# A four-layer fused block on one core: 16-head scores as 32-row tiles, keys and values projected in earlier stages, one loop over 16 samples

## The chip, the cores and the metric

One core of a Trainium2 chip. The metric is device time in microseconds (us) of the whole program, one launch. The program computes 16 samples of 128 tokens with 256 channels, all kept in on-chip memory from stage to stage.

## The reference

Four layers, each a gated mixer and a gated feed-forward part on `x` (16, 128, 256), every part behind a layer norm and added back. Cut to the parts that the change touches:

```python
x = x + tanh(g_xattn[0]) * wkv(layernorm(x), ctx)              # stage 1
x = x + tanh(g_ffn[0])   * quantised_mlp(layernorm(x))         # stage 2
x = x + tanh(g_xattn[1]) * long_conv(ctx, ctx, layernorm(x))   # stage 3
x = x + tanh(g_ffn[1])   * L1_ffn(layernorm(x))    # 8 experts, top 2, float32
x = x + tanh(g_xattn[2]) * L2_xattn(layernorm(x), ctx, ctx)    # 8 heads
x = x + tanh(g_ffn[2])   * L2_ffn(layernorm(x))    # 8 experts, top 2, bf16, and a shared one
x = x + tanh(g_xattn[3]) * L3_xattn(layernorm(x), ctx, mask)   # 16 heads
x = x + tanh(g_ffn[3])   * mlp(layernorm(x))

def L3_xattn(x, cond, mask):                   # head width D = 16
    q = w8a8(x, wq, bq)                        # rows and weights rounded to 255 levels
    k = cond @ wk.T + bk
    v = cond @ wv.T + bv
    scores = einsum('bhnd,bhld->bhnl', q, k) / 4 + mask[:, None]
    o = softmax(scores) @ v                    # per head
    return w8a8(o, wo, bo)
```

## The kernel before

The kernel is one hand-written program for the five engines, with semaphores by hand. A stage has one function for each engine (`m1_tensor`, `m2_vector`, `attn3_scalar`, and so on), and an engine goes through its functions one after the other, so the order in which the code is written is the order in which each engine and each DMA queue works. `prime` gives a semaphore a first count, which is why waits have a `+ 1` or `+ 2`.

**First mixture (L1_ffn).** After routing, POOL scatters every token's row, as a bf16 high part beside a low part, to the DRAM tensor `slots`, sorted by expert (L1034). The loop then takes 39 blocks of 128 slots (`NB1`). For block j, `m1_sync` loads the rows into `m4_blk[j % 2]` (L1167); `turn_rows` (L1105) turns them on PE by 4 transposes into bank 0; `gathered` (L974), a copy on DVE, brings them to `m4_xg[j % 3]`; `up` (L1119) makes the hidden layer in 12 passes of 512 columns; `hidden` (DVE) and ACT form the activation; `turn_hidden` (L1131) transposes it; and `down` (L1141) multiplies it by the second weight matrix. On PE the order in one turn of the loop is up(j), turn_rows(j + 2), down(j - 2), turn_hidden(j - 1). The SP queue carries the row loads and, between them, the loads and stores of the keys of the next stage (`a2_keys_load`, `a2_keys_out`).

**Attention of 8 heads (L2_xattn).** `attn2_tensor` works on two tiles of the array, one on the rows from 0 and one on those from 64: scores are products of 48 rows (L1507), and shifted scores products of 51 rows (L1528). Its first score waits for `query_halves`, which SP writes to DRAM and reads back. ACT begins the stage with copies of the values.

**Second mixture (L2_ffn).** In the head, `routed_tensor` transposes the normalised x (L250) and makes the router's logits with products of 8 columns (L290). DVE's `m2_route` chooses two experts a token, with one exponential on ACT between (L1706), PE turns the weights of the choice (L1723, 16 transposes), and ACT copies them to `comb2T`. The loop has 4 groups of 512 tokens with 13 parts each: four 512-column products and a spreading one (L1736, L1739) into banks 0 to 5 by turns, a tanh on ACT, and two operations on DVE (L1685, L1689). A part's banks are free when DVE has done the part two back. The down products (L1758, L1761) of a group stand between the parts of the next.

**Attention of 16 heads (L3_xattn).** The prologue stands at the head of `attn3_*`. DVE rounds the weights to levels (from L1886 to L1909). PE multiplies the context by the key weights (L2113) and the value weights (L2126), and ACT evicts the keys to `a3_kT`. DVE normalises x, quantises all four groups of four samples, and adds the value bias. PE turns the quantised rows. Then come two loops of 8 samples (`NT3`), four groups of four heads to a sample:

- `project` (L2144), `turn_queries` (L2151): queries of sample q + 2, made, scaled on ACT, transposed in float32.
- ACT writes them to `a3_qm`, masked so that each of 4 variants holds 1 head of every 32 rows. DVE's `queries` (L1962) copies the four 32-row slices of `a3_qm` into `a3_qz`, 128 rows high and zero elsewhere:

```python
last = nc.vector.tensor_copy(a3_qz[q % 2][32 * j:32 * j + 32, j * 2 * C:(j + 1) * 2 * C],
                             a3_qm[q % 2][32 * j:32 * j + 32, :])
```

- POOL's `keys` (L1854) copies the sample's keys to `a3_k`.
- `scores` (L2163): 4 products of 128 rows and 128 columns for a group of four heads, into bank j.
- DVE's `masked` adds the mask (L1951) and takes the row maximum (L1954); POOL subtracts it (L1869); ACT takes the exponential; PE transposes (L2172); ACT copies (L2081); PE multiplies by the values (L2184), which have 17 columns, the last of ones.
- DVE's `output` (L1971 to L1980) divides and quantises, PE turns (L2195) and multiplies by the output weights (L2202), DVE's `scaled` (L1986) scales, and POOL adds to x (L1860).

On PE a step k is scores(k + 4), turn(k), values(k - 1), and one of project, turn_queries, turn_output and output. Scores of group k + 4 wait for DVE to have masked group k, whose bank they take. All operands of scores, transposes and value products are float32.

The feed-forward part that follows is not changed but for the place of its load, `f3_sync`.

## Time and profile before

| what | value |
| --- | --- |
| median of 3 runs | 1451.61 us (1447.92 to 1454.25) |
| profiled execution, device time | 1453.68 us |
| its span in the profile | 1451.8 us |
| its mean granted TensorE clock | 0.771 of 2.4 GHz |
| PE busy | 956.2 us (66%), 7044 instructions |
| DVE busy | 992.5 us (68%), 1969 instructions |
| ACT busy | 500.5 us (34%), 945 instructions |
| POOL busy | 655.1 us (45%), 671 instructions |
| chain that ended last | PE 39%, DVE 37%, POOL 9%, issue 7%, DMA 3%, ACT 3% |

How to read it: a time of the profile is counted from the start of its span, and the device time is 1.9 us more than the span. Busy shares are means over stages that are limited by different engines; a stage's own limit is read from its own stretch. "Issue" is time in which an engine waited for nothing that the profile shows. PEclk is the share of full clock granted to TensorE, and a matmul's length in a row depends on it. Approximate stretches: first two layers to 457, blocks of the first mixture 457 to 641, gathers 641 to 675, 8-head attention 675 to 905, head of the second mixture 905 to 943 and its loop to 1085, prologue of the 16-head attention to 1138, its two loops 1137.9 to 1236.8 to 1335.6, and the last part to the end.

### The profile page before, as it was taken

To read this page: it belongs to the slowest core of one execution; us is meant where nothing else is said; L and a number is where in the kernel's file an instruction comes from. 1 tells how busy PE (TensorE), PEld (TensorE's weight loads), DVE (VectorE), ACT (ScalarE), POOL (GpSimd) and SP (SyncE) were. 2 spreads that over 40 slices of the span, in tenths; PEclk is the share of its full clock that TensorE was granted. 3 is DMA by queue.
4 is the path that set the end of the run, shared out by engine and by line. 5 is a ranking of instruction groups with operands and counts; after the bars stand their busy time and mean duration, and the time that the engine had idled before them with its cause. 6 is when DMAs were issued, how large, how long until landed. Compare 5 with 4: busy or idle time off the path is not lost.

```text
span 1451.8 us, 20376 instructions
## 1 busy us (share of the span) xinstructions
PE 956.2 (66%) x7044; PEld 651.4 (45%) x7044; DVE 992.5 (68%) x1969; ACT 500.5 (34%) x945; POOL 655.1 (45%) x671
## 2 busy tenths in 40 slices
PE   1301365887603999950266666689977798896798
PEld 1100134665502666630133334624444698785355
DVE  6999887999522666638688885555556797796532
ACT  2310342000201444440266667122213464564421
POOL 3841533876353333337467777300002453453643
PEclk9555678999556999985555555589998898897799
DMA  9230020110022344445411110200000000000000
GB/s 360 86 101 0 30 58 0 51 48 4 1 76 95 107 144 145 145 148 159 101 36 32 33 35 12 107 0 1 1 0 0 1 2 1 1 1 1 1 30 30
DMA packets 53683, 79.29 MB, mean 55 GB/s; under 512 B 6096, under 2 KB 40144, under 8 KB 53072
## 3 DMA queue, kind: packets, MB, share of 16 engines
q1 hardware_dynamic: 44464, 62.32, 13.5%
q0 software_dynamic: 3504, 10.56, 2.5%
q10 hardware_dynamic: 5616, 5.11, 1.0%
q8 instruction: 60, 0.98, 0.3%
q14 instruction: 39, 0.32, 0.1%
HBM read 56.08 MB, written 24.05 MB: 55 GB/s over the span
## 4 chain that ended last, share of the span: by engine, by line
PE 39%; DVE 37%; POOL 9%; issue 7%; DMA 3%; ACT 3%; SPq 1%; DVEq 0%; ACTq 0%; POOLq 0%
PE bank L1119 7%; DVE work L1375 5%; PE bank L2347 4%; PE bank L1141 3%; PE bank L1736 3%; POOL work L679 2%; POOL expert_rows L1034 2%; DVE work L1951 2%; PE bank L250 2%; PE bank L1745 2%; DVE work L421 2%; DVE stats L209 2%; PE bank L290 2%; DVE work L558 2%; DVE work L560 2%
## 5 line engine op out<-in xcount | busy, mean ns | idle before, releaser
L1039 POOL TENSOR_TENSOR wq<-stg,wq 128x512 bf16<-128x512 f32 x39 | 60.1, 1541 | 128.5 <-ACT wq L1087 128.5
L1119 PE MATMUL bank<-work,stg 128*128 x468 | 108.6, 382 | 0.7 <-issue 0.7
L1375 DVE TENSOR_REDUCE work<-bank 128x2 f32<-128x512 f32 x128 | 82.0, 682 | 39.4 <-PE bank L1507 39.4
L1312 POOL TENSOR_TENSOR xn<-work,xn 128x512 bf16<-128x512 f32 x64 | 80.2, 1275 | 38.7 <-ACT xn L1494 38.7
L1485 ACT ACTIVATE work<-bank 128x512 f32<-128x512 f32 x128 | 69.3, 594 | 79.5 <-PE bank L1528 79.4
L237 POOL TENSOR_TENSOR rstd<-veps,nhalf 128x4 f32<-128x4 f32 x32 | 33.2, 1080 | 133.9 <-DVE veps L228 123.5
L974 DVE COPY stg<-bank 128x512 bf16<-128x512 bf16 x39 | 16.6, 425 | 107.6 <-PE bank L1105 107.6
L1869 POOL TENSOR_TENSOR work<-work,a_c 128x512 f32<-128x512 f32 x64 | 65.8, 1042 | 45.4 <-DVE a_c L1954 45.1
L679 POOL TENSOR_TENSOR work<-ctxT 128x256 f32<-128x256 f32 x128 | 74.8, 612 | 25.3 <-PE bank L770 25.1
L1507 PE MATMUL bank<-work 48*128 48x256 bf16 x256 | 39.0, 403 | 63.8 <-DMA work<-query_halves 33.7
L250 PE MATMUL bank<-ident,xn 128*128 128x128 f32 x160 | 35.4, 405 | 67.9 <-DVE xn L240 67.9
L2184 PE MATMUL bank<-work 128*128 128x17 f32 x512 | 67.9, 266 | 13.0 <-ACT work L2081 13.0
L1685 DVE SCALAR_TENSOR_TENSOR work<-work,bank 128x512 f32<-128x512 f32 x52 | 35.7, 686 | 57.9 <-ACT work L1715 57.9
L2184 PEld LDWEIGHTS bank<-work 128*128 128x128 f32 x512 | 67.5, 205 | 16.5 <-ACT work L2081 16.3
L1839 POOL MEMSET work<- 128x2048 f32 x2 | 3.5, 1804 | 157.1 <-DVE x L1655 157.1
L2163 PE MATMUL bank<-work 128*128 128x128 f32 x512 | 70.3, 285 | 0.0
L2347 PE MATMUL bank<-work 128*128 128x512 bf16 x288 | 65.1, 388 | 6.1 <-POOL work L2277 4.7
L720 DVE TENSOR_REDUCE wq<-work 128x64 f32<-128x512 f32 x64 | 68.3, 1072 | 0.0
L1119 PEld LDWEIGHTS bank<-work,stg 128*128 128x128 bf16 x468 | 44.5, 98 | 47.9 <-issue 2.7
L1715 ACT ACTIVATE work<-bank 128x512 f32<-128x512 f32 x52 | 31.1, 597 | 100.4 <-PE bank L1739 74.8
L2163 PEld LDWEIGHTS bank<-work 128*128 128x128 f32 x512 | 64.0, 198 | 1.0 <-DVE work L1962 0.7
L250 PEld LDWEIGHTS bank<-ident,xn 128*128 128x128 f32 x160 | 30.8, 217 | 71.4 <-DVE xn L240 71.3
(325 smaller groups left out, 2757.3 us busy)
## 6 DMA issues: line engine op xcount, KB each, us to landing
stg<-in_experts SPq DMA_DIRECT2D x24, 512.0 KB, 3.6
xT<-in_keys SPq DMA_DIRECT2D x16, 512.0 KB, 4.1
expert_rows<-work SPq DMA_DIRECT2D x1, 4992.0 KB, 32.0
xT<-expert_rows SPq DMA_DIRECT2D x39, 128.0 KB, 2.0
expert_outs<-xn ACTq DMA_DIRECT2D x39, 128.0 KB, 1.8
key_halves<-xT SPq DMA_DIRECT2D x16, 256.0 KB, 4.3
work<-key_halves SPq DMA_DIRECT2D x16, 256.0 KB, 5.4
query_halves<-work SPq DMA_DIRECT2D x48, 64.0 KB
```

Of the source, the lines that this page charges most:

```text
L250: last = nc.tensor.transpose(out[2 * p + c][:, b * P:(b + 1) * P], src(p, b, c), idt)
L679: last = nc.gpsimd.tensor_tensor(conv_kv[h % 2][:, c * KV:(c + 1) * KV].rearrange("p (b i j) -> p b i j", i=HD1, j=HD1), k.unsqueeze(3).to ...
L720: nc.vector.tensor_reduce(conv_s[p].rearrange("p (a s) -> p a s", s=S)[:, :, (h - 1) * HD1:h * HD1], conv_z[(h - 1) % 3].rearrange("p (a i ...
L1039: nc.gpsimd.tensor_tensor(h[:, I1:2 * I1], m4_a[j % 2], h[:, 0:I1], ALU.subtract).then_inc(m4_lo, 1)
L1119: last = nc.tensor.matmul(bank[1 + 2 * (j % 2) + u][:, :], m4_xg[j % 3][:, (a * CK + c) * P:(a * CK + c + 1) * P], w[:, o:o + I1], start=c ...
L1312: nc.gpsimd.tensor_tensor(p[:, 2 * C:4 * C], a2_p[n % 4], p[:, 0:2 * C], ALU.subtract).then_inc(a2_lo, 1)
L1375: nc.vector.tensor_reduce(a2_nmax[b % 2][:, 2 * h:2 * h + 2], bank[n % 2][:, :].rearrange("p (q l) -> p q l", q=2), AX.X, ALU.max, negate= ...
L1485: nc.scalar.activation(a2_p[n % 4], bank[2 + hh][:, :], ACT.Exp).then_inc(a2_exp, 1)
L1869: nc.gpsimd.tensor_tensor(pv, pv, m.unsqueeze(2).to_broadcast([P, 4, S]), ALU.subtract).then_inc(a3["sub"], 1)
L2163: last = nc.tensor.matmul(bank[j][:, n * S:(n + 1) * S], a3_qz[q % 2][:, (4 * j + n) * S:(4 * j + n + 1) * S], a3_k[q % 2][:, o * S:(o + 1 ...
L2184: last = nc.tensor.matmul(bank[6][:, h * A3V:(h + 1) * A3V], a3_pT[k % 2][:, n * P:(n + 1) * P], a3_va[:, ds(((i * NT3 + q) * H3 + h) * A3 ...
L2347: last = nc.tensor.matmul(bank[n % 4][:, :], f3_w(layer, w)[:, o:o + P], rhs, start=k == 0, stop=k == len(steps) - 1)
```

## The change

In words, stage by stage:

1. **Mixture rows.** `turn_rows` and `gathered` go. SP loads each block with a transposing DMA (`dma_start_transpose`) from `slots` straight into `m4_xg[j % 3]`, once `up(j - 3)` has been issued and done.
2. **Keys of the 16-head attention.** Their weights are loaded after the last block of the first mixture, at the head of `attn2_sync`, ahead of the key and query loads. `a3_keys_tensor` and `a3_keys_scalar` stand at the head of `attn2_tensor` and behind ACT's value copies in `attn2_scalar`. The keys now stay in `wb`.
3. **Values.** `a3_values_tensor(n)`, for pairs n of samples, stands in `m2_tensor`: pairs 0 to 2 ahead of the transposes of x, 3 to 7 between the router's products and the turn of the weights of the choice, which now also waits for all pairs to be evicted. The bias is a product of one row of ones, and ACT evicts. ACT's pairs 0 to 4 stand ahead of its exponential, 5 to 7 behind it.
4. **Weights.** Their preparation on DVE stands behind part 4 of group 1 in the loop of the second mixture, ACT's rounding behind part 6. The loads of the value, the query/output and the last part's weights are asked for when the 8-head values are done, the mask's when the second mixture is.
5. **Prologue.** Only group 0 of x is quantised and turned ahead of the loop. Groups 1 to 3 are normalised, ranged and quantised by DVE in the steps j = 1, 2, 3 of samples 0, 4 and 8, and their rows go to the DRAM tensor `xq3` and come back by four transposing DMAs each; `project` of samples 4, 8 and 12 waits for them.
6. **Loop.** One loop of 16 samples. The copies of `queries` and `keys`, `a3_qz` and `a3_k`, go: scores read 32 rows of `a3_qm` and of `a3_kT` at row 32j, for groups j and j + 1 in turn, 8 products at a time, at every second step.

The diff, cut to its core:

```diff
         def m1_tensor(pe):
...
             def up(j):
-                pe.wait_ge(m4_xgr, j + 1)
+                pe.wait_ge(m4_blk_in[j % 3], 16 * (j // 3 + 1))
...
             for j in range(NB1 + 2):
                 if j < NB1:
                     weights[j] = up(j)
-                if j + 2 < NB1:
-                    turn_rows(j + 2)
                 if j >= 2:
                     down(j - 2, weights.pop(j - 2))
...
         def m1_sync(sp):
             def rows_in(j):
-                if j >= 2:
-                    sp.wait_ge(m4_xt, j - 1)
-                sp.dma_start(m4_blk[j % 2], dram["slots"][j * P:(j + 1) * P, :]).then_inc(m4_blk_in[j % 2], 16)
+                if j >= 3:
+                    sp.wait_ge(m4_up, j - 2)
+                sp.dma_start_transpose(m4_xg[j % 3].rearrange("p (q r) -> p q r", r=P),
+                                       dram["slots"][j * P:(j + 1) * P, :]).then_inc(m4_blk_in[j % 3], 16)
...
         def attn2_tensor(pe):
+            a3_keys_tensor(pe)
...
+        def a3_key_load(sp):
+            sp.wait_ge(m4_down, NB1)
+            sp.dma_start(a3_wk, dram["w3_kT"]).then_inc(load["k3"], 16)
+
+        def a3_keys_tensor(pe):
+            pe.wait_ge(load["k3"], 16)
+            for k in range(CK * NG):
+                o, g = k % 2, k // 2
+                if k >= 4:
+                    pe.wait_ge(a3["kr"], k - 3)
+                for c in range(CK):
+                    last = nc.tensor.matmul(bank[k % 4][:, :], a3_wk[:, c * C + o * P:c * C + (o + 1) * P],
+                                            ctxT[:, c * B * S + g * GT:c * B * S + (g + 1) * GT], start=c == 0,
+                                            stop=c == CK - 1)
+                last.then_inc(a3["kk"], 1)
+            pe.wait_ge(a3["kr"], CK * NG)
...
         def m2_vector(dve):
...
+                        if m == 4 and g == 1:
+                            a3_weights_vector(dve)
...
         def m2_scalar(act):
             norm_scalar(act, 6)
+            for n in range(5):
+                a3_values_scalar(act, n)
             act.wait_ge(m2_routed, 1)
             nc.scalar.activation(r6[3], r6[0], ACT.Exp, scale=-1.0).then_inc(m2_gated, 1)
+            for n in range(5, 8):
+                a3_values_scalar(act, n)
...
         def m2_tensor(pe):
             prime(pe, m2_down)
+            for n in range(3):
+                a3_values_tensor(pe, n)
             routed_tensor(pe, 6, 1, bank[6]).then_inc(m2_scored, 1)
+            for n in range(3, 8):
+                a3_values_tensor(pe, n)
             pe.wait_ge(m2_routed, 2)
+            pe.wait_ge(a3["vr"], 8)
...
+            for b in (2 * n, 2 * n + 1):
+                for c in range(CK):
+                    nc.tensor.matmul(bank[A3_VBANK[n]][:, (b % 2) * C:(b % 2 + 1) * C],
+                                     ctxT[:, c * B * S + b * S:c * B * S + (b + 1) * S], a3_wv[:, c * C:(c + 1) * C],
+                                     start=c == 0, stop=False)
+                last = nc.tensor.matmul(bank[A3_VBANK[n]][:, (b % 2) * C:(b % 2 + 1) * C], ones[0:1, :],
+                                        row("bv")[0:1, :], start=False, stop=True)
+            last.then_inc(a3["v"], 1)
...
+        def attn3_sync(sp):
+            sp.wait_ge(a2_pv, B * H2)
+            sp.dma_start(a3_wv, dram["w3_vT"]).then_inc(load["v3"], 16)
+            sp.dma_start(a3_w, dram["w3_qo"]).then_inc(load["wb"], 16)
+            f3_sync(sp)
+            sp.wait_ge(x_done[6], X_DONES[6])
...
+            for g in range(1, NG):
+                sp.wait_ge(a3["xb"], g + 2)
+                sp.dma_start(dram["xq3"][g].rearrange("b s c -> s b c"),
+                             xq3_b[g % 2].rearrange("p (b c) -> p b c", c=C)).then_inc(a3["xout"], 16)
+                sp.wait_ge(a3["xout"], 16 * g)
+                if g > 1:
+                    sp.wait_ge(a3["xin"], 64 * (g - 1))
+                for b in range(GB):
+                    at = (g * GB + b) * S
+                    sp.dma_start_transpose(xqT.rearrange("p (c s) -> p c s", c=CK)[:, :, at:at + S],
+                                           dram["xq3"][g, b]).then_inc(a3["xin"], 16)
...
+            def scores(k):
+                q = k // 4
+                if k % 4 == 0:
+                    pe.wait_ge(a3["qm"], q + 2)
+                pe.wait_ge(a3["sm"], free_at(0, KT3, k + 1, 4) + 1)
+                for n in range(4):
+                    for j in (k % 4, k % 4 + 1):
+                        o = n // 2
+                        at = slice(32 * j, 32 * j + 32)
+                        last = nc.tensor.matmul(bank[j][:, n * S:(n + 1) * S],
+                                                a3_qm[q % 2][at, n * S:(n + 1) * S],
+                                                a3_kT[at, o * B * S + q * S:o * B * S + (q + 1) * S], start=True,
+                                                stop=True)
+                        if n == 3:
+                            last.then_inc(a3["s"], 1)
```

**How it moves the order.** PE at the head of the second mixture, before: after the last transposes of the 8-head stage (L1555) come the transposes of x (L250), the router's products (L290) and the turn of the weights of the choice (L1723).

```order
2855 L1555 MATMUL bank<-ident,work 128x128 x2
2856 L250 MATMUL bank<-ident,xn 128x128 x16
2857 L290 MATMUL bank<-routers,xT 128x8 x8
2858 L250 MATMUL bank<-ident,xn 128x128 x8
2859 L290 MATMUL bank<-routers,xT 128x8 x8
2860 L250 MATMUL bank<-ident,xn 128x128 x8
2861 L290 MATMUL bank<-routers,xT 128x8 x16
2862 L1723 MATMUL bank<-identb,work 8x128 x16
```

The same place in the change, from the third of three value pairs (L1841 the products with `stg`, the value weights; L1844 the bias) to the first of the five pairs that stand behind the router:

```order
2829 L1841 MATMUL bank<-stg,ctxT 128x256 x2
2830 L1844 MATMUL bank<-rows,ones 128x256
2831 L250 MATMUL bank<-ident,xn 128x128 x16
2832 L290 MATMUL bank<-routers,xT 128x8 x8
2833 L250 MATMUL bank<-ident,xn 128x128 x8
2834 L290 MATMUL bank<-routers,xT 128x8 x8
2835 L250 MATMUL bank<-ident,xn 128x128 x8
2836 L290 MATMUL bank<-routers,xT 128x8 x16
2837 L1841 MATMUL bank<-stg,ctxT 128x256 x2
2838 L1844 MATMUL bank<-rows,ones 128x256
```

Six such couples of rows stand ahead of L250 and ten behind L290, and only then comes the turn, now L1714.

PE in the 16-head loop before, three steps (`bank` is PSUM, `work` and `wq` operands in on-chip memory):

```order
3075 L2163 MATMUL bank<-work 128x128 x4
3076 L2172 MATMUL bank<-ident,work 128x128 x4
3077 L2184 MATMUL bank<-work 128x17 x4
3078 L2202 MATMUL bank<-wq,work 128x256 x2
3079 L2163 MATMUL bank<-work 128x128 x4
3080 L2172 MATMUL bank<-ident,work 128x128 x4
3081 L2184 MATMUL bank<-work 128x17 x4
3082 L2144 MATMUL bank<-wq,xT 128x256 x2
3083 L2163 MATMUL bank<-work 128x128 x4
```

And in the change, one double step and the start of the next (L2169 are the scores, L2180 the transposes, L2192 the value products, L2149 and L2156 the queries):

```order
3042 L2169 MATMUL bank<-wb,work 128x128 x8
3043 L2180 MATMUL bank<-ident,work 128x128 x4
3044 L2192 MATMUL bank<-work 128x17 x4
3045 L2149 MATMUL bank<-wq,xT 128x256 x2
3046 L2180 MATMUL bank<-ident,work 128x128 x4
3047 L2192 MATMUL bank<-work 128x17 x4
3048 L2156 MATMUL bank<-ident,work 128x128 x2
3049 L2169 MATMUL bank<-wb,work 128x128 x8
3050 L2180 MATMUL bank<-ident,work 128x128 x4
3051 L2192 MATMUL bank<-work 128x17 x4
```

Scores of two groups now stand together at every second step; nothing else changes places.

DVE in the loop of the second mixture in the change, at the end of part 4 of group 1 (L1663 and L1667 are the two operations of a part) and the start of what is put in:

```order
896 L1667 TENSOR_TENSOR work<-work,bank 128x512
897 L1859 TENSOR_REDUCE a_c<-stg 128x4
898 L1860 TENSOR_SCALAR a_c<-a_c 128x4
899 L1861 RECIPROCAL a_c<-a_c 128x4
900 L1863 TENSOR_SCALAR stg<-stg,a_c 128x256 x4
901 L1865 TENSOR_SCALAR stg<-stg 128x1024
902 L1869 TENSOR_REDUCE a_c<-ident 128x1
903 L1873 TENSOR_SCALAR a_c<-a_c 128x1
904 L1875 TENSOR_SCALAR a_c<-cols,a_c 128x1
```

and its end, with part 5 behind it:

```order
912 L1877 TENSOR_SCALAR wq<-rows,gates 128x256
913 L1878 MEMSET work 128x256
914 L1880 TENSOR_SCALAR stg<-ident,a_c,gates 128x128 x2
915 L1663 SCALAR_TENSOR_TENSOR work<-work,bank 128x512
916 L1667 TENSOR_TENSOR work<-work,bank 128x512
```

The seven operations left out between the two pieces are small ones like the last three of the first; part 5 follows the whole of it.

## Rows read from the trace of the kernel before

**Rows 1.** The page, 40 slices: granted TensorE clock, tenths of full speed.

```profile
PEclk9555678999556999985555555589998898897799
```

**Rows 2.** Windows: PE, PEld, DVE, ACT, POOL busy (count), PEclk, DMA share, GB/s.

```profile
911.00:933.00 22.00, 20.59 (x96) 20.10 (x96) 10.24 (x19) 4.35 (x8) 9.24 (x11) 0.50 0.32 110
...
1152.00:1220.00 68.00, 63.31 (x577) 61.99 (x577) 64.11 (x130) 45.00 (x98) 35.09 (x42) 1.00 0.01 2
1224.00:1232.00 8.00, 7.79 (x42) 7.62 (x41) 0.99 (x3) 2.41 (x6) 0.72 (x1) 0.52 0.01 2
675.00:905.00 230.00, 130.98 (x2092) 75.92 (x2090) 175.77 (x377) 134.92 (x272) 160.28 (x144) 0.50 0.19 49
```

**Rows 3.** Timeline, 480 to 494: start, length, engine, line, operation [idle, releaser].

```profile
482.47 0.39 PE L1105 MATMUL bank<-identb,xT 128*128 128x128 bf16 x4
...
487.04 0.39 PE L1105 MATMUL bank<-identb,xT 128*128 128x128 bf16 x4
...
487.26 1.47 PE L1141 MATMUL bank<-work,wq 128*128 x12
```

**Rows 4.** Timeline, 1180 to 1204: two samples of the 16-head loop.

```profile
1186.77 1.78 DVE L1962 COPY work<-work 32x512 f32<-32x512 f32 x4
...
1197.22 1.78 DVE L1962 COPY work<-work 32x512 f32<-32x512 f32 x4
```

**Rows 5.** Chain that ended last, 440 to 470: start, length, what.

```profile
450.88 4.03 DMA xT<-expert_rows
...
457.25 3.98 PE bank L1119 x12
```

**Rows 6.** Timeline, 1086 to 1142: prologue of the 16-head attention.

```profile
1086.13 1.22 DVE L1886 TENSOR_REDUCE a_c<-wb 128x4 f32<-128x1024 f32 x1 [0.53 <-DVE x L1655]
...
1094.42 0.27 DVE L1909 MEMSET work<- 128x256 f32 x1 [0.31 <-DVE wq L1908]
...
1115.22 3.67 PE L2126 MATMUL bank<-wb,ctxT 128*128 128x256 f32 x16
...
1137.89 0.61 PE L2144 MATMUL bank<-wq,xT 128*128 128x256 bf16 x2 [1.18 <-ACT xT L2036]
```

**Rows 7.** Timeline, 670 to 676: first scores of 8 heads.

```profile
674.49 0.61 PE L1507 MATMUL bank<-work 48*128 48x256 bf16 x4 [33.71 <-DMA work<-query_halves]
```

**Rows 8.** DMA issues: KB each, us from issue to landing.

```profile
work<-key_halves SPq DMA_DIRECT2D x16, 256.0 KB, 5.4
...
work<-in_s_gate SPq DMA_DIRECT2D x1, 256.0 KB, 3.9
...
wb<-in_mask SPq DMA_DIRECT2D x1, 0.5 KB, 10.4
```

**Rows 9.** Timeline, 905 to 965: head of the second mixture.

```profile
911.60 1.97 PE L250 MATMUL bank<-ident,xn 128*128 128x128 f32 x8 [5.10 <-DVE xn L240]
...
926.00 6.83 PE L290 MATMUL bank<-routers,xT 128*128 128x8 f32 x32
...
940.02 1.87 PE L1723 MATMUL bank<-identb,work 128*8 128x128 bf16 x16 [7.18 <-DVE work L1650]
```

**Rows 10.** Timeline, 960 to 1002: loop of the second mixture.

```profile
987.30 0.69 DVE L1689 TENSOR_TENSOR work<-work,bank 128x512 bf16<-128x512 f32 x1
...
990.49 1.04 PE L1736 MATMUL bank<-work 128*128 128x512 bf16 x4
```

**Rows 11.** Chain that ended last, 1137 to 1240: TensorE work in the 16-head loop.

```profile
1143.26 3.27 PE bank L2163 x16
...
1225.74 1.52 PE bank L2184 x8
...
1227.47 0.85 PE bank L2172 x4
...
1229.85 0.43 PE bank L2202 x2
```

**Rows 12.** Timeline, 760 to 772: weight loads of tiles, 8 heads.

```profile
763.61 0.13 PEld L1528 LDWEIGHTS bank<-work 51*128 51x128 bf16 x4
```

More of the change, by code:

```diff
@@ L1574, in attn2_sync @@
         def attn2_sync(sp):
+            a3_key_load(sp)
             a2_keys_in(sp)
@@ new lines, in whole @@
+            def whole(g):
+                act.wait_ge(a3["xr"], g + 1)
+                if g >= 3:
+                    act.wait_ge(a3["xout"], 16 * (g - 2))
+                nc.scalar.activation(xq3_b[g % 2], xq3_f[g % 2], ACT.Copy, bias=-MAGIC).then_inc(a3["xb"], 1)
+            whole(0)
+            act.wait_ge(tr_ready, TR_AT[7] + 2)
+            for c in range(CK):
+                last = nc.scalar.activation(xqT[:, c * B * S:c * B * S + GT], bank[c][:, 0:256].bitcast(BF16), ACT.Copy)
+            last.then_inc(xT_ready, 1)
@@ new lines, in attn3_tensor @@
+            for q in range(2):
+                project(q)
+                turn_queries(q)
+            for k in range(0, 4, 2):
+                scores(k)
+            for k in range(KT3):
+                q, j = k // 4, k % 4
+                if k % 2 == 0 and k + 4 < KT3:
+                    scores(k + 4)
+                turn(k)
+                if k:
+                    values(k - 1)
+                if j == 0 and q + 2 < B:
+                    project(q + 2)
+                if j == 1 and q + 2 < B:
+                    turn_queries(q + 2)
+                if j == 2 and q >= 1:
+                    turn_output(q - 1)
+                if j == 3 and q >= 1:
+                    output(q - 1)
```

622 lines of the change are left out of this document (265 added, 357 removed).

## The prediction, made before the changed kernel ran

> **What bounds the kernel now.** I read the clock in the page's 40 slices first [rows 1], then the busy windows of the stages [rows 2], then the timeline of each place that the change touches. The program is a row of stages, each waiting for the last sample of the one before, so what a stage's own bound gains or loses is gained or lost in the total. Of the stages that change, the mixture's block loop (457 to 641) gives TensorE (PE) a block each 4.57 us with no gap between its groups [rows 3]. The attention of 8 heads (675 to 905) has PE busy for 131 of 230 us, at a granted clock of 0.50 (1.2 GHz) throughout; the head of the second mixture (911 to 943) is a chain on PE, also at 0.50 [rows 2]. The attention of 16 heads has a prologue (1086 to 1138) of VectorE (DVE) and PE work in turn, then two loops of 8 samples, each sample 10.45 us (from 1186.77 to 1197.22) [rows 4]. In them DVE is the tightest, with 64.1 of 68 us busy, and PE is close behind, with 63.3 at 1.00 (2.4 GHz) [rows 2].
>
> Most hangs on what PE did while its clock was low [rows 2]. From 911 to 933 it was busy for 20.6 of 22 us, with transposes and 8-column products, at 0.50. From 1224 to 1232, with the last scores over, it was busy for 7.8 of 8 us with transposes and 17-column products, and the clock had fallen to 0.52. The 8-head stage multiplies tiles of 48 and 51 rows and stayed at 0.50 for 230 us. In the 16-head loop, where the clock is 1.00, scores over all 128 rows stand between the transposes. The change takes just these away.
>
> **The change part by part.**
> *Mixture rows turned by their load.* PE loses 4 transposes a block, 0.22 us of its 4.57 (from 487.04 to 487.26) [rows 3]: 37 blocks, 8.1 us. Ahead of the first block a load took 4.03 us, and 2.3 passed from its end to the first product [rows 5]; the two turns and copies in that go, but a turning load may land later than a plain one, so I take 1 us. DVE's copy lies beside PE's work. The load is now released by the product three blocks back, on SP's queue, which also carries the keys' transfers; two whole blocks, 8.7 us, stand against the 4.03. Sum -9; bounds -10.4 and, with the load as the bound, +32 (third rival).
> *Keys beside the gathers.* 32 passes of 512 columns are four times a group of 16 passes of 256, 3.67 us at full clock [rows 6]: 15 us, or 29 at half; and 8 evictions on ScalarE (ACT). PE is idle for 33.7 us before its first score at 674.5 [rows 7]. The load asked for at 641 lands 4 us later, and with half clock for the first part the products end by 665: nothing. Without that cover they would cost their 15 to 29 us. One more DMA ahead of the 16 key loads costs an issue of 0.4 us in the same gap.
> *Values in the head of the second mixture.* The values of four samples were 16 passes, 3.67 us at 1.00 [rows 6]. A pair now takes 12, 4 of them for the bias, which keep PE as long: 2.75 us at 1.00, 5.5 at the 0.50 of this stage. Three pairs stand ahead of the first transpose, five ahead of the weights' turn, L1723. The values' weights are asked for at 905 and land 3.9 later [rows 8], so three pairs end at 909 + 16.5 = 925.5, and the first transpose, at 911.6, moves by 13.9. From there to the router's last product stay 21.2 us (911.6 to 932.8), so 946.8; five pairs more end at 974.3. L1723 began at 940.0 [rows 9]: +34. DVE's routing can't use the gap: ACT does the fifth pair before the exponential that DVE waits for. It ends at 965 all the same, ahead of PE. Bounds +17, with the clock at 1.00, and +36.
> *Weights of the attention in the loop of the second mixture.* DVE's work from 1086.13 to 1094.69, 8.6 us [rows 6], now stands behind group 1's fifth block, which ended at 988.0. PE has work until 990.5; the product that began there waits for DVE's sixth block, now at 998 [rows 10]: 7.6 us, and a little for the clock after such a gap, +9. Bounds +5 and +12.
> *Prologue.* What is left from the last x of the mixture to the first projection: statistics 2.8, root 1.1, normalisation 1.4, range 1.7, levels 1.9, rounding 1.1, transposes and copies 2.2: from 1086.1 to 1098.5, where it was 1137.9 [rows 6]: -39.4. The mask's load, 10.4 us [rows 8], now starts at 1085.7 and is there at 1096, ahead of the first score at 1104. Groups 1 to 3 move into the loop, some 6 us of DVE each; their rows go out and back by DMA with a sample's time to do it in. Bounds -41 and -36.
> *One loop, scores in 32-row tiles.* DVE loses its four copies, 1.78 us a sample [rows 4], and comes to 8.6; POOL loses its key copies. PE keeps its 32 score passes a sample, but of 32 rows, on two tiles in turn. In the 8-head stage, at the same half clock, four 256-column products on two tiles take 0.61 us, where two on all rows take 0.43 [rows 7, 11], and their four weight loads together 0.13 [rows 12]: tiles run beside each other, so I halve the scores' time. But the loop starts at 0.50, and by the reading above nothing in it raises that. At 0.50 a group costs 1.52 for its values and 0.85 for its transposes, a projection 0.43, twice a sample, and the sample's other transposes 0.6 [rows 11]: 4 x 2.37 + 1.5 = 11.0. Sixteen score passes took 3.27 us at 0.50 [rows 11], so 32 would take 6.5; halved 3.3, and 0.3 for going between tilings: 14.6, above DVE's 8.6 and ACT's 6.9 (45 of 68 us in 6.5 samples) [rows 2], so PE is the bound and covers the groups' DVE work. The loop: 16 x 14.6 + 13 for start and drain (a loop has 15.2 now: 98.9 less 8 x 10.46) = 247, where it is 197.7 (1137.9 to 1335.6): +49. Bounds: -27 at full clock (16 x 8.6, 15.2, and 18 for the groups), +101 if the tiles' loads go one by one.
>
> Sum: -9 + 34 + 9 - 39.4 + 49 = +43.6. The profiled execution took 1453.7 us (its span 1451.8), 2.1 above the median of the runs shown: 1497.3 - 2.1 = **1495 us**. The forecast's own range is 1475 to 1515.
>
> **The rivals.**
> *The clock comes up in the loop.* Then PE needs 7.8 a sample, DVE is the bound at 8.6, and the term is -27 for +49: 1419 us, faster. For it: before the change the clock was up by 1152, 9 us after the first scores [rows 2, 11], and scores of four groups back to back still open the loop. It decides as soon as tiled scores hold the clock as full ones do. Against it: the 230 us of the 8-head stage. The Trainium skill (TensorE: Matmul & The Clock Gate, "Why this matters for your kernels") says that keeping TensorE busy without a break gets it the full clock; by that rule the loop would run at it and come to the 1419 us. By that rule the stretch from 911 to 933 would not have stayed at 0.50.
> *The tiles' weight loads go one by one.* If two tiles can't load together, scores stay at 6.5 a sample: +52, 1547 us. The 0.13 us above speaks against it, but those are bf16.
> *The turning load becomes the mixture's bound.* It decides from 4.35 us a block. At 5.4, what a plain load of twice the bytes takes on that queue [rows 8], 39 blocks cost 0.83 each more than now: +32 for -9, 1536 us. The Trainium skill (VectorE: DVE Perf Modes, "The three transpose paths") gives 1309 ns for turning 128x128 by DMA; four of them are 5.24 us, an estimate by that page, and the term would be +26.
> *The clock rises in the value products.* Eight passes of their twelve are wide and over all rows. Then some 15 us of the +34 go: 1480 us.
>
> **How the numbers follow.** Forecast 0.48; clock up in the loop 0.19; loads one by one 0.13; turning load 0.08; clock up in the values 0.12. The range leaves out the first rival and ends just beyond the slowest: 1450 to 1550. A measurement of this kernel can tell some 0.5%, 7 us, from no change. Faster by more than that: the first rival and a little of the others' tails, 0.21; within it 0.04; slower 0.75.
>
> **What would show it.** Right: a clock of 0.50 through the 16-head loop, PE busy nearly all the time there and DVE for some 60%, 14.6 us a sample; no transposes of rows in the mixture; the turn of the second mixture's weights near 965 (974.3 less 9); one PE gap of some 7 us in its loop; a prologue near 12 us. Wrong: a clock of 1.00 in the loop with periods below 10 (first rival); 3.3 us rather than 1.6 for two groups' scores (second); PE waiting for DMA in every mixture block (third); value pairs of 2.7 us (fourth). PE waits at the projections of samples 4, 8 and 12 would show that the rows' way out and back, priced at nothing, is too slow.

## The result and the profile after

The changed kernel takes 1509.15 us, the median of 4 runs (1502.27 to 1510.8), and the kernel before 1450.03 us (4 runs, 1447.92 to 1454.25). The ratio is 1.0391, with a 95% interval from 1.0354 to 1.0427: slower by 59 us between the medians, inside the range forecast and 14 us above the predicted 1495. The profiled execution of the changed kernel took 1510.8 us, with a span of 1509.0.

The granted clock in the page's 40 slices, to be held against [rows 1]. A slice is now 37.7 us, so the 16-head loop is slices 31 to 37:

```profile
PEclk9555678998559999965555555598995555555699
```

It stands at 5 tenths all through the loop, where it stood at 8 and 9 before. The windows (columns as in [rows 2]: PE, PEld, DVE, ACT, POOL busy, PEclk, DMA share, GB/s) of the 8-head stage, the value products in the mixture's head, the 16-head loop and the last part:

```profile
680.00:905.00 225.00, 133.58 (x2086) 78.35 (x2085) 166.55 (x368) 134.88 (x272) 153.60 (x138) 0.50 0.19 49
904.00:919.00 15.00, 15.00 (x30) 7.86 (x28) 5.24 (x10) 0.00 (x0) 1.67 (x2) 0.50 0.19 79
...
1160.00:1370.00 210.00, 210.00 (x1199) 192.82 (x1198) 124.73 (x259) 97.28 (x203) 71.82 (x71) 0.50 0.03 8
...
1395.00:1509.00 114.00, 92.98 (x506) 53.95 (x512) 40.57 (x65) 32.98 (x50) 58.58 (x47) 0.89 0.06 19
```

In the loop PE is busy for 210.00 of 210 us at 0.50, and DVE for 124.7 of 210 (59%, the forecast had some 60%). Before, it was 63.3 of 68 at 1.00 [rows 2]. PE is the bound, and nothing on other engines reaches the end.

**Mixture blocks**, PE's timeline (start, length, engine, line, operation). The down products L1118 answer to L1141 of [rows 3]:

```profile
481.32 1.47 PE L1118 MATMUL bank<-work,wq 128*128 x12
...
485.66 1.47 PE L1118 MATMUL bank<-work,wq 128*128 x12
...
490.10 1.47 PE L1118 MATMUL bank<-work,wq 128*128 x12
```

Blocks come every 4.34 and 4.44 us for 4.57. The turning load lands 2.8 us after its issue, the rows' way back into the 16-head stage 2.4 (DMA issues: count, us to landing):

```profile
stg<-expert_rows SPq DMA_TRANSPOSE x39, 2.8
...
xT<-query_rows SPq DMA_TRANSPOSE x12, 2.4
```

**Keys and the first scores of 8 heads**, PE's timeline. In brackets is the idle time before, and who ended it:

```profile
631.49 1.54 PE L1118 MATMUL bank<-work,wq 128*128 x12 [0.87 <-DVE wq L982]
635.92 15.70 PE L1818 MATMUL bank<-ctxT,stg 128*128 128x512 f32 x32 [2.88 <-DMA stg<-in_w_kT]
666.86 0.61 PE L1484 MATMUL bank<-work 48*128 48x256 bf16 x4 [15.25 <-DMA work<-query_halves]
```

The last down product starts at 631.49, the key products take 15.7 us from 635.92, and PE is idle again for 15.25 us before the first score. That score came 33.7 us after the last work before it [rows 7]; the keys lie wholly in that gap. They took 15.7 us where 15 to 29 were forecast, since the granted clock was 0.90 from 635 to 652.

**The head of the second mixture**, timeline of PE:

```profile
906.63 2.08 PE L1841 MATMUL bank<-stg,ctxT 128*128 128x256 f32 x4
...
908.64 1.22 PE L1844 MATMUL bank<-rows,ones 1*128 1x256 f32 x2
...
909.78 2.08 PE L1841 MATMUL bank<-stg,ctxT 128*128 128x256 f32 x4
...
919.25 3.67 PE L250 MATMUL bank<-ident,xn 128*128 128x128 f32 x16
...
932.74 6.83 PE L290 MATMUL bank<-routers,xT 128*128 128x8 f32 x32
...
939.43 2.05 PE L1841 MATMUL bank<-stg,ctxT 128*128 128x256 f32 x4
...
971.79 1.87 PE L1714 MATMUL bank<-identb,work 128*8 128x128 bf16 x16 [0.78 <-ACT work L1851]
```

From 906.63 to 909.78 it is one sample's products and its bias every 3.15 us, a pair 6.3 us. The turn of the weights of the choice is at 971.79, for 940.02 in [rows 9].

**The weights in the mixture's loop**, timeline of PE and DVE:

```profile
1019.88 1.03 PE L1727 MATMUL bank<-work 128*128 128x512 bf16 x4
...
1024.98 0.60 DVE L1880 TENSOR_SCALAR stg<-ident,a_c,gates 128x128 f32<-128x128 f32 x2
...
1026.21 0.69 DVE L1667 TENSOR_TENSOR work<-work,bank 128x512 bf16<-128x512 f32 x1
...
1027.35 1.49 PE L1727 MATMUL bank<-work 128*128 128x512 bf16 x3 [6.13 <-DVE work L1667]
```

DVE ends the preparation at 1025.6, its next part at 1026.9, and PE, which was out of work, had waited 6.13 us.

**The prologue**, from the last x of the mixture to the first projection, to be held against [rows 6]:

```profile
1122.03 1.41 DVE L1633 SCALAR_TENSOR_TENSOR x<-bank,gates,x 128x512 f32<-128x512 f32 x2 [8.54 <-PE bank L1752]
...
1136.18 0.61 PE L2149 MATMUL bank<-wq,xT 128*128 128x256 bf16 x2 [1.18 <-ACT xT L2059]
```

**A sample of the 16-head loop**, PE's timeline: the scores of two groups, a transpose, a value product, and the same scores one sample later.

```profile
1244.56 2.08 PE L2169 MATMUL bank<-wb,work 32*128 32x128 f32 x16
1246.57 1.11 PE L2180 MATMUL bank<-ident,work 128*128 128x128 f32 x4
1247.47 1.73 PE L2192 MATMUL bank<-work 128*128 128x17 f32 x8
...
1260.02 2.08 PE L2169 MATMUL bank<-wb,work 32*128 32x128 f32 x16
```

15.46 us a sample. The scores of two groups take 2.01 us, a transpose 0.90, the values 1.57.

The whole as a table, by the same events in both traces (the runs of before first, then after):

| event | before | after | running difference | of this step | forecast |
| --- | --- | --- | --- | --- | --- |
| last down product of the first mixture | 639.29 | 631.49 | -7.8 | -7.8 | -9 |
| last transpose of the 8-head stage | 905.82 | 898.51 | -7.3 | +0.5 | 0 |
| turn of the weights of the choice | 940.02 | 971.79 | +31.8 | +39.1 | +34 |
| last x of the second mixture (DVE) | 1084.20 | 1122.03 | +37.8 | +6.1 | +9 |
| first projection | 1137.89 | 1136.18 | -1.7 | -39.5 | -39.4 |
| last output product | 1334.37 | 1391.55 | +57.2 | +58.9 | +49 |
| end of the span | 1451.8 | 1509.0 | +57.2 | 0.0 | 0 |

### The profile page after: what moved, and what is told of

The parts are those of the page before. It is cut to its first block, busy times and chain, and to the rows that moved or that the text cites. A ratio compares the mean times of both kernels' runs of the same rounds, so it can differ in the third digit from the quotient of the medians.

```text
span 1509.0 us, 19818 instructions
## 1 busy us (share of the span) xinstructions
PE 1053.4 (70%) x6860; PEld 721.7 (48%) x6896; DVE 940.9 (62%) x1850; ACT 502.3 (33%) x947; POOL 638.7 (42%) x637
## 4 chain that ended last, share of the span: by engine, by line
PE 50%; DVE 29%; POOL 9%; issue 6%; DMA 3%; ACT 2%; SPq 1%; DVEq 0%; ACTq 0%; POOLq 0%
PE bank L1096 7%; PE bank L2192 6%; DVE work L1349 4%; PE bank L2169 4%; PE bank L2180 4%; PE bank L2354 3%; PE bank L1118 3%; PE bank L1727 2%; PE bank L1841 2%; PE bank L250 2%; POOL work L679 2%; POOL expert_rows L1021 2%; PE bank L1736 2%; DVE work L421 2%; DVE stats L209 2%
## 5 line engine op out<-in xcount | busy, mean ns | idle before, releaser
L1096 PE MATMUL bank<-work,stg 128*128 x449 | 104.6, 383 | 56.5 <-issue 55.5
L2192 PEld LDWEIGHTS bank<-work 128*128 128x128 f32 x512 | 116.7, 333 | 1.2 <-ACT work L2104 0.8
L2192 PE MATMUL bank<-work 128*128 128x17 f32 x512 | 110.9, 358 | 0.2 <-ACT work L2104 0.2
L974 DVE SCALAR_TENSOR_TENSOR stg<-xn,bank 128x512 f32<-128x512 f32 x39 | 26.8, 688 | 121.4 <-ACT xn L1069 121.4
L1663 DVE SCALAR_TENSOR_TENSOR work<-work,bank 128x512 f32<-128x512 f32 x52 | 35.7, 686 | 70.2 <-ACT work L1699 69.6
L250 PE MATMUL bank<-ident,xn 128*128 128x128 f32 x160 | 35.2, 405 | 62.3 <-DVE xn L240 62.2
L1985 DVE TENSOR_TENSOR work<-bank,work 128x512 f32<-128x512 f32 x64 | 44.0, 687 | 43.9 <-PE bank L2169 43.4
L2180 PE MATMUL bank<-ident,work 128*128 128x128 f32 x256 | 69.5, 426 | 0.0
L2169 PE MATMUL bank<-wb,work 32*128 32x128 f32 x512 | 65.4, 436 | 1.2 <-DVE work L1985 1.2
L240 DVE TENSOR_SCALAR xn<-x,mv,rstd 128x256 f32<-128x256 f32 x112 | 42.5, 449 | 38.1 <-PE bank L250 15.2
```

The lines of the kernel that those rows point to most:

```text
L250: last = nc.tensor.transpose(out[2 * p + c][:, b * P:(b + 1) * P], src(p, b, c), idt)
L1096: last = nc.tensor.matmul(bank[1 + 2 * (j % 2) + u][:, :], m4_xg[j % 3][:, (a * CK + c) * P:(a * CK + c + 1) * P], w[:, o:o + I1], start=c ...
L2169: last = nc.tensor.matmul(bank[j][:, n * S:(n + 1) * S], a3_qm[q % 2][at, n * S:(n + 1) * S], a3_kT[at, o * B * S + q * S:o * B * S + (q + ...
L2180: last = nc.tensor.transpose(bank[4 + k % 2][:, n * P:(n + 1) * P], a3_p[k % 8][:, n * P:(n + 1) * P], ident[:, :])
L2192: last = nc.tensor.matmul(bank[6][:, h * A3V:(h + 1) * A3V], a3_pT[k % 2][:, n * P:(n + 1) * P], a3_va[:, (q * H3 + h) * A3V:(q * H3 + h + ...
```

## The experiments

All times are of the whole program. The kernel before, run beside each set, took 1451.39, 1451.1 and 1451.65 us.

### Does the loop stay at half clock because its scores fill 32 rows?

`full_rows`: the scores take 128 rows again, zero-padded, in the same order and number.

```diff
-                        at = slice(32 * j, 32 * j + 32)
+                        at = slice(0, P)
                         last = nc.tensor.matmul(bank[j][:, n * S:(n + 1) * S],
-                                                a3_qm[q % 2][at, n * S:(n + 1) * S],
+                                                a3_qz[q % 2][at, (4 * j + n) * S:(4 * j + n + 1) * S],
                                                 a3_kT[at, o * B * S + q * S:o * B * S + (q + 1) * S], start=True,
```

> The changed kernel, but the scores take all 128 rows again: DVE copies the four 32-row slices of the queries into a zero-padded tile as before (4 copies a sample, 1.78 us), the keys are read where they lie; order and pairing of the score products stay. Theory (the 16-head loop stays at 1.2 GHz because its scores fill only 32 rows of the array): the granted clock comes to 1.00 in the loop, DVE is the bound again at some 10.4 us a sample and 6 us more for each of three groups, the loop takes about 200 us for 255, the program about 1454 us. Rival (the clock is low for another reason, such as the idle prologue or the single long loop): it stays at 0.50, a sample takes 15.46 - 4.02 + 6.54 = 18.0 us on PE, the program about 1550 us.

`half_rows`: the same with `at = slice(64 * (j // 2), 64 * (j // 2) + 64)`.

> As full_rows, but each score product takes the 64 rows that hold its 32 non-zero ones, so that the result is the same and the passes are as many. If any number of rows over 32 will do for the clock: 1.00 and about 1454 us as full_rows. If the clock wants the rows filled: 0.50 and some 1550 us, where the two groups of a pair share a 64-row tile and can't run side by side.

full_rows took 1471.93 us (ratio to the kernel before 1.0119, 1.0077 to 1.0161), half_rows 1560.5 (one run). The window of full_rows over most of its loop, then that of half_rows:

```profile
1180.00:1340.00 160.00, 141.02 (x1132) 134.61 (x1130) 142.37 (x291) 87.99 (x192) 66.70 (x67) 0.89 0.03 8
```

```profile
1160.00:1400.00 240.00, 240.00 (x1120) 224.25 (x1120) 139.31 (x295) 93.12 (x195) 67.85 (x66) 0.50 0.03 7
```

The clock came back with the rows: 0.89 in one, 0.50 through 240 us of the other, and the only edit between the two is the slice. PE was busy for 141 of 160 us in the first and for 240 of 240 in the second, so it is not idle time that holds the clock down. Nor is it being busy all the time: in the kernel before, PE was busy for 179.9 of 184 us in the first mixture's blocks (457 to 641) at 0.99, and in full_rows the clock rises in the scores that open the loop while PE is busy for 6.00 of 6 us (1144 to 1150, at 0.58) and then for 2.00 of 2 (1150 to 1152, at 1.00). This settles the main step of the prediction. full_rows missed its own expectation of 1454 by 18 us. The loop there takes 217 us (1139.1 to 1355.8), not 200. A sample takes 10.8 us for 10.4, and at each of the three groups that DVE quantises in the loop PE waits and comes out of it at half clock, as the timeline shows:

```profile
1205.40 1.95 PE L2188 MATMUL bank<-wb,work 128*128 128x128 f32 x16
...
1211.97 2.05 PE L2188 MATMUL bank<-wb,work 128*128 128x128 f32 x16 [1.79 <-DVE work L1988]
...
1217.34 0.59 PE L2168 MATMUL bank<-wq,xT 128*128 128x256 bf16 x2 [2.09 <-DVE work L2027]
...
1220.21 1.89 PE L2211 MATMUL bank<-work 128*128 128x17 f32 x8 [1.42 <-ACT work L2123]
...
1222.40 3.62 PE L2188 MATMUL bank<-wb,work 128*128 128x128 f32 x16
```

Scores of 1.95 us come back as scores of 3.62 after waits of 1.79, 2.09 and 1.42 us. The price of a group is DVE's 6 us and, as an estimate from the 217 us (16 samples of 10.8, some 15 for start and drain, three groups for the rest), some 4 us of slow passes behind it.

Another 3 us are lost ahead of the loop, and they are no matter of the clock. The zero-padded tile has to be cleared, which POOL does in the prologue, while DVE quantises group 0. The quantising operations in the changed kernel, then the clearing and the same operations in full_rows:

```profile
1130.96 1.14 DVE L1965 TENSOR_SCALAR work<-xn,a_c 128x256 f32<-128x256 f32 x4
```

```profile
1130.56 3.54 POOL L1914 MEMSET work<- 128x2048 f32 x2
...
1130.79 4.23 DVE L1969 TENSOR_SCALAR work<-xn,a_c 128x256 f32<-128x256 f32 x4
```

DVE's four operations took 4.23 us for 1.14 beside POOL's clearing, and the first projection came at 1139.1 for 1136.2. That the clearing is the cause is argued from these rows; no run moves it alone.

### Do the tiles run side by side?

`one_tile_at_a_time`: the two loops of the score products change places.

```diff
-                for n in range(4):
-                    for j in (k % 4, k % 4 + 1):
+                for j in (k % 4, k % 4 + 1):
+                    for n in range(4):
```

> The changed kernel, with the 4 score products of group j first and then those of j + 1, instead of in turn. Theory (products on two 32-row tiles run side by side when they are issued in turn): the 16 passes of a pair take 3.27 us for 2.01, a sample 18.0 us for 15.46, the program about 1550 us. Rival (a 32-row pass is short by itself, or the two never overlap): no change, 1509 us.

It took 1540.88 us (one run). The scores of a pair of groups and what follows them, PE's timeline of half_rows, then of one_tile_at_a_time:

```profile
1246.50 3.78 PE L2188 MATMUL bank<-wb,work 64*128 64x128 f32 x16
1250.21 1.12 PE L2199 MATMUL bank<-ident,work 128*128 128x128 f32 x4
```

```profile
1248.55 3.09 PE L2169 MATMUL bank<-wb,work 32*128 32x128 f32 x16
1251.57 1.11 PE L2180 MATMUL bank<-ident,work 128*128 128x128 f32 x4
```

From start to next start the 16 passes take 3.71 us with 64 rows, 3.02 with 32 rows in one tile after the other, and 2.01 in turn, all at 0.50. So two tiles do overlap, and save a third and not half. The expectation had 3.27 us for the passes one tile after the other, the time of 16 passes on 128 rows; on 32 rows it was 3.02, and so the program came to 1541 and not 1550. The Trainium skill (TensorE: Matmul & The Clock Gate, "Why this matters for your kernels") says that products on distinct groups of 32 rows run at the same time; the trace agrees in direction, with 2.01 for 3.02. Without the overlap the changed kernel would have been this one, near the 1547 us of my second rival.

### What keeps the clock down in the value products?

`bias_on_all_rows`: `flip` holds 1/128 in every place, and the bias is in every row.

```diff
-                last = nc.tensor.matmul(bank[A3_VBANK[n]][:, (b % 2) * C:(b % 2 + 1) * C], ones[0:1, :],
-                                        row("bv")[0:1, :], start=False, stop=True)
+                last = nc.tensor.matmul(bank[A3_VBANK[n]][:, (b % 2) * C:(b % 2 + 1) * C], flip[:, :],
+                                        row("bv"), start=False, stop=True)
```

> The changed kernel, but the bias of the values is a product of 128 rows (1/128 in each, the bias in each row) instead of one row. As many passes of as many columns. Theory (one pass in three on a single row keeps the clock down in the value products): the clock rises to 1.00 in them, a pair of samples goes from 6.3 to about 3 us, the program to some 1485 us. Rival (the clock stays at 0.50 in this stage whatever the rows): a pair stays at 5.5 to 6.3 us, the program at 1503 to 1509 us.

It took 1479.79 us (ratio 1.0186, 1.0162 to 1.021), 29 us less than the changed kernel. PE's timeline at the five pairs behind the router, and the windows of the router and of the pairs:

```profile
929.10 2.05 PE L1844 MATMUL bank<-stg,ctxT 128*128 128x256 f32 x4
930.95 1.06 PE L1847 MATMUL bank<-rows,flip 128*128 128x256 f32 x2
931.80 1.91 PE L1844 MATMUL bank<-stg,ctxT 128*128 128x256 f32 x4
...
935.93 1.03 PE L1844 MATMUL bank<-stg,ctxT 128*128 128x256 f32 x4
936.79 0.59 PE L1847 MATMUL bank<-rows,flip 128*128 128x256 f32 x2
937.22 1.03 PE L1844 MATMUL bank<-stg,ctxT 128*128 128x256 f32 x4
...
945.93 1.05 PE L1715 MATMUL bank<-identb,work 128*8 128x128 bf16 x16 [0.78 <-ACT work L1854]
```

```profile
919.00:934.00 15.00, 15.00 (x61) 14.01 (x62) 3.14 (x6) 2.56 (x5) 2.40 (x4) 0.50 0.00 0
934.00:960.00 26.00, 21.81 (x96) 12.96 (x94) 11.94 (x28) 8.30 (x14) 0.00 (x0) 0.92 0.00 1
```

The five pairs start at 0.50, with 2.70 us a sample; then the clock rises and a sample takes 1.29 (935.93 to 937.22), a pair 2.6 for 6.3. It had been down before, with PE busy for 15.00 of 15 us, most of them in the transposes and 8-column products of the router. Two things show here. At the same 0.50 a sample cost 3.15 us with a bias of one row and 2.70 with one of 128, so the product on one row was dearer, not cheaper, than the one on 128. And with one pass in three on a single row the clock stayed at half for 31 us.

### Where do the weights cost nothing?

`weights_in_head`: the preparation stands before the routing.

```diff
-                        if m == 4 and g == 1:
-                            a3_weights_vector(dve)
...
             dve.wait_ge(m2_xr, NG)
+            a3_weights_vector(dve)
             m2_route(dve)
```

> The changed kernel with one edit: DVE prepares the weights while it waits for the router's logits in the head of the second mixture, instead of in its loop. If the 6.1 us that PE waits behind part 4 of group 1 are the whole price: that gap is gone, and the program takes about 1503 us. If the wait only comes up elsewhere (the routing starts late): 1509 us.

1501.63 us (one run). The time alone tells little, since the changed kernel's own four runs lie between 1502.27 and 1510.8; the traces tell more. PE's wait of 6.13 us is gone, with no other in the loop over 2.0, the mixture's loop (from the turn of the weights of the choice to the last x) takes 141.5 us for 150.2, and nothing came up elsewhere. DVE has finished at 935.8 and then waits for the router until 939.28. So the preparation cost 8.7 us where it stood: the wait, and passes at half clock behind it (in PE's rows shown for that place in the changed kernel, three passes after the wait took 1.49 us, and four before it 1.03).

### The part that was right by itself

`turning_load_alone`: the kernel before with part 1 of the change and nothing else (its diff is that of `m1_tensor`, `m1_sync` and `m1_vector` above).

> The kernel before with part 1 of the change alone: the mixture's rows turned by their load. By my reading 8 to 9 us of PE's path go: about 1443 us, and PE waits for no load in the block loop. If its effect on the rest of the SP queue (the keys' loads and stores) takes it back: 1451 us.

1441.39 us, ratio 0.9935 (0.9914 to 0.9956): this part of the change pays for itself as it stands.

### Putting the parts together

`dve_copies_all` is full_rows, bias_on_all_rows and weights_in_head in one.

> full_rows and bias_on_all_rows together, and the weights' preparation moved from the loop of the second mixture to DVE's wait for the router's logits in its head. If the gains simply add: 1472 less the 29 us of bias_on_all_rows, less the 6 us gap of PE in the mixture's loop, about 1437 us, faster than the kernel before by some 14. If the two clock gains share one cause and the second is worth nothing once the first is there: about 1465.

1436.63 us, ratio 0.9883 (0.9848 to 0.9919). The three gains of single edits, 37, 29 and 7.5 us, add up to within 2 us: each stage is repaired by itself.

Then the copies were given to POOL, which has room (58.2 of 140 us busy in dve_copies_all), since DVE is the bound of this loop:

```diff
+                for j in range(4):
+                    pool.wait_ge(pool_step, pt.now())
+                    last = nc.gpsimd.tensor_copy(a3_qz[q % 2][32 * j:32 * j + 32, j * 2 * C:(j + 1) * 2 * C],
+                                                 a3_qm[q % 2][32 * j:32 * j + 32, :])
...
+                if j == 3 and q + 2 < B:
+                    queries(q + 2)
```

> As dve_copies_all, but POOL makes the four zero-padding copies of the queries instead of DVE. Theory (with the clock at 1.00 the 16-head loop is bound by DVE, and PE comes next at 9.7 to 9.8 us a sample): a sample takes 9.8 us for 10.8, less lost at the three groups, the program about 1410 us. Rival (POOL's copies are slow, and delay its subtractions, which the exponentials wait for): no better than dve_copies_all, POOL's copies over 3 us a sample and PE waiting for ACT.

1477.85 us, ratio 1.0171 (1.0139 to 1.0204): the rival. But not by the copies' length, which is 2.6 us a sample, under the 3 that the rival named. What PE waited for between 1150 and 1340, from the chain of waits (total, times, longest):

```profile
PE bank L2220 <- ACT work L2132: 40.8, 12, 5.6
```

In dve_copies_all the same wait comes to 13.0 us, with none over 2.0. POOL subtracts the maxima some groups ahead of PE's transposes, and stood there for what its copies need: in the timeline a copy starts at 1188.75, after 4.68 us of waiting, where ACT's masked queries end at 1188.69. (The profile names PE's scores, which end at about the same time; which of the two came last is not shown.) The exponentials behind it came late. `pool_copies_later` moves the copies one step on, with their waits to match:

```diff
-                if j == 3 and q + 2 < B:
-                    queries(q + 2)
+                if j == 2 and 1 <= q < B - 1:
+                    queries(q + 1)
```

> As pool_copies_all, where POOL stood some 5 us a sample waiting for queries that PE and ACT had not made yet, with its subtractions queued behind. The copies of sample q + 1 now stand behind the subtraction of group 2 of sample q, one step later (after four more subtractions). Theory (POOL's place in the order was at fault, not its 2.6 us of copies): a sample comes to 9.8 us, the program to about 1410 us. Rival (POOL's copies contend with DVE or delay the subtractions anyway): 1437 us or more.

1516.22 us, ratio 1.0439 (1.0392 to 1.0486): worse again, and my theory of the place fell in this form. The same view of it:

```profile
PE bank L2197 <- POOL work L1930: 62.3, 10, 10.4
```

Now PE's scores wait for the copies, ten times, up to 10.4 us: POOL's add to x (L1945), which waits for DVE, stands ahead of them, and each gap brings passes at half clock. A copy on POOL is cheap, but this loop's POOL order has waits on both sides of every place tried. Whether a place between these two is free was not tried, so whether POOL can take the copies at all stays open.

Last, the value products went back behind the mixture's loop, four pairs ahead of the turn of the first rows and four behind it.

> As pool_copies_all, but the value products go back to the prologue of the 16-head attention, four pairs of samples ahead of the turn of the first rows and four behind it, in place of the second mixture's head. Theory (right behind the mixture's loop the clock is at 1.00, and PE is free for some 10 us there, so 8 pairs of 2.6 us cost about 9): the head of the mixture is back at the 28 us it took before, the prologue takes some 22 us for 13, the sum 5 us less than pool_copies_all. Rival (the clock falls in the prologue): the pairs take 5 us, the sum 10 or more above it.

1482.18 us, ratio 1.0207 (1.0168 to 1.0246), and in the trace 1478.7 for 1484.5. That looks like the 5 us forecast, but by the medians it is 4 us the other way, within the scatter of either kernel's runs (1474.97 to 1486.2 for pool_copies_all), so no difference is shown. This kernel multiplies by other value weights than the reference, since the rounded weights take their place ahead of the products; their number and form are the same. `values_behind_loop` and `values_behind_loop_dve` keep the rounded weights elsewhere:

```diff
-        a3_wb = stg[:, 512:1024].bitcast(BF16)
+        a3_wb = work[:, 12544:13056].bitcast(BF16)
```

> As pool_copies_later, with the value products in the prologue of the 16-head attention as in values_in_prologue, whose rounded weights had overwritten the value weights; they now have a place of their own. By the traces of values_in_prologue and pool_copies_all (1478.7 and 1484.5 us of span): some 6 us less than pool_copies_later. If ACT's evictions or the bank order were what made the difference small: the same within 0.5%.

> As values_behind_loop, but with DVE's copies as in dve_copies_all (1437 us): by the same 6 us, about 1431 us.

They took 1511.89 us (1.0426, 1.0394 to 1.0459), against 1516.22 with the same POOL order, and 1433.18 us (0.9882, 0.9851 to 0.9914), against 1436.63 with DVE's copies. The move is worth 3 to 4 us each time, less than two runs' difference can tell for certain. Its PE timeline in the prologue:

```profile
1079.92 1.03 PE L1835 MATMUL bank<-stg,ctxT 128*128 128x256 f32 x4
...
1081.22 1.03 PE L1835 MATMUL bank<-stg,ctxT 128*128 128x256 f32 x4
...
1089.14 1.03 PE L2153 MATMUL bank<-identb,work 128*128 128x128 bf16 x8 [3.87 <-ACT work L2065]
```

The products run at 1.29 us a sample, since the clock was up from the loop ahead. But then PE waits 3.87 us for the first rows, and comes out of it at half clock: the turn of the rows takes 1.03 us, and the next product 2.02. From the end of the mixture's products to the first projection it is 29.8 us (1073.8 to 1103.6), where dve_copies_all, the same but for the place of the products, took 17.6 (1086.5 to 1104.0); the expectation had 22 for 13. So the products cost 12.2 us in the prologue. From the last transpose of the 8-head stage to the turn of the weights of the choice it is 34.1 us (898.0 to 932.1), where dve_copies_all took 46.3 (897.9 to 944.1): at full clock for the most part, they had cost the same 12.2 us in the head. What the two traces differ by, 6.9 us, lies in the 16-head loop (210.1 us for 216.8), whose code is the same in both, so the move itself gained nothing there.

The best of these, values_behind_loop_dve, beats the kernel before by 1.2%. It keeps the turning load, the keys in the gap, the short prologue and the single loop, and leaves the 32-row tiles and the one-row bias out.

## Why the prediction was right, and which of its terms missed

**Clock in the loop.** Forecast 0.50 throughout; measured 0.50, with PE busy all the time. The reason given (full-row scores held the clock, and the change takes them away) was read from three windows of before [rows 2]; full_rows against half_rows shows it. The rule quoted beside the first rival, that keeping TensorE busy gets it the full clock (the Trainium skill, TensorE: Matmul & The Clock Gate, "Why this matters for your kernels"), does not hold in this kernel's 16-head loop: 210.00 of 210 us busy at 0.50.

**The size of the loop**, +49 forecast and +58.9 measured, is the term that was off most. The step that failed is "so I halve the scores' time": the 32 passes take 4.0 us a sample, not 3.6, since the overlap is 2.01 of 3.02 and not half. The two figures quoted for it did not bear the halving: 0.61 us for four products on two tiles against 0.43 for two on all rows is 0.71 of the time, which would have made 4.6 us of the 6.5. The rest of the sample was 11.44 for my 11.0: four groups at 2.45 us rather than 2.37, and 1.65 for 1.5. Together 0.86 us a sample, 14 in 16 samples. Start and drain took 8 us for my 13, and this second miss hid 5 us of the first: that part of the closeness is luck.

**The values**, +34 forecast and +39.1 measured. Pairs took 6.3 us for my 5.5, because I costed a product of one row as one of 128; it takes 0.45 us more a sample at the same clock. Eight pairs make 6.4 us. The half clock was forecast, as that of the stage, and the cause, the one-row bias, was not, so the level came out right by luck: the rival "eight passes of their twelve are wide and over all rows, the clock rises" was lost by the other four passes, as bias_on_all_rows shows.

**The weights.** By weights_in_head they cost 8.7 us, the +9 forecast. The wait was 6.1 us for my 7.6, since DVE's preparation took 7.0 us (1018.57 to 1025.58) and not 8.6: in the kernel before, one small operation of it (L1887) had taken 1.85 us for 0.17, beside POOL's clearing of tiles (L1839, 3.55 us from 1085.67). The table's +6.1 is less than 8.7, since the mixture's loop without the preparation takes 141.5 us where the kernel before took 144.2; why is not shown. **The prologue** gave back 39.5 for 39.4, and the groups' way through DRAM, priced at nothing, cost nothing, since PE has but one wait in the loop, of 1.2 us. **The mixture** gave 7.8 for 9: 7.3 from the first product to the last down product (8.1 forecast), and 0.5 ahead of the first (1 forecast). **The keys** cost nothing, in the gap named.

**The turning load as the bound** did not come: 2.8 us from issue to landing. The Trainium skill (VectorE: DVE Perf Modes, "The three transpose paths") would have made it 5.24, by the estimate on record; the measurement decides, and a block waits for no load.

## What to carry to other kernels

A product that fills fewer rows of the array saves passes and can cost the clock for everything around it: before a change to small tiles, look in the windows for which work stands between the transposes and narrow products when the granted clock is at 1.00, and price the stage at half clock if that work goes. Zero-padding, or a bias spread over all rows, can be the faster form though it computes nothing. And a step that is moved off the prologue is free only where its engine waits anyway: the same DVE work cost 8.7 us in one place and nothing 90 us earlier.

## What the runs showed of the hardware

- Busy is not the same as full clock. With scores on 64 rows the clock stayed at 0.50 while PE was busy for 240 of 240 us; with 128 rows it was at 0.89 while PE was busy for 141 of 160.
- One pass in three on a single row held a run of 256-column products at 0.50 for 31 us; with those passes on 128 rows the clock rose from 0.50 within the run, and a pair of samples took 2.6 us for 6.3.
- 16 passes of 128 columns at 0.50 took 3.71 us on 64 rows, 3.02 on 32 rows one tile after the other, 2.01 on two tiles in turn.
- A one-row product of 256 columns (two passes) cost 0.45 us more than one on 128 rows at the same clock, with a gap of 0.65 us ahead of its weight load and of the next one on 128 rows.
- DVE's TENSOR_SCALAR operations took longer beside POOL's clearing of tiles: four of 128x256 float32 4.23 us for 1.14, and one of 128x4 1.85 us for 0.17.
- A transposing DMA of a 128x512 bf16 block from DRAM landed 2.8 us after its issue, and 39 of them hid behind blocks of 4.35 us.
